# A transformer block on eight cores: the second block of x moves ahead of the queries' weights, and the keys' latents of two blocks are projected first

## The chip, the cores and the metric

The kernel runs on the 8 cores of one Trainium2 chip, each core on one sequence of the batch of eight. A core has a matrix engine (TensorE, PE in the rows; the loading of its stationary operand is PEld), a vector engine (VectorE, DVE), a scalar engine (ScalarE, ACT), GpSimd (POOL) and SyncE (SP), which here only issues transfers. The metric is the device time of the slowest core in microseconds (us); lower is better.

## The reference

For every sequence (2048 tokens, 1024 features) one block of a transformer is computed: attention with latent projections, a residual sum and a layer norm, and then a feed-forward part with fake-quantized weights and another layer norm. The change touches only the first projections of the attention:

```
c_q = x @ W_DQ                       # queries' latents, 256 wide
Qc, Qr = c_q @ W_UQ, rope(c_q @ W_QR)
c_kv = x @ W_DKV                     # keys' latents, 256 wide
Kc, V = c_kv @ W_UK, c_kv @ W_UV
Kr = rope(x @ W_KR)
scores = [Qc, Qr] @ [Kc, Kr].T       # then softmax, @ V, @ W_O
```

## The kernel before, in words

Everything is written out by hand: each engine runs its own list of instructions and waits on counted semaphores. x arrives transposed (features on the partitions) in four blocks of 512 tokens; the first block comes in four pieces of 1024 columns (tile XA, semaphores `d_x0`), the other three in one transfer each (`d_x1`). All weights of this stage, the rotary tables RC and RDm and x itself are loaded by GpSimd's one queue, in the order of the `load` lines in `pool`; the transfers turn f32 into bf16 on their way.

The projections are a list, `groups`, that PE, ACT and DVE all walk in the same order. Group k fills PSUM bank `BK[(k + 4) % 8]`, and PE waits before group k until group k - 8 was taken out of its bank. The kinds are: "kv" (keys' latents: 8 matmuls of 128x512 for each half m, XA with WDKV), "q" (queries' latents, the same with WDQ), "kr" (rotary part of the keys, 8 matmuls with WKR), which together make stage A of a block; and "qr"/"qs" (rotary part of the queries and its swapped twin, WQR), "v" (values, WUV), 2 matmuls each, which make stage B of a block. "pq"/"pk" are the first heads' queries and keys. ACT takes out kv, q and v; DVE takes out kr, qr and qs, multiplying them by the tables. Stage A of blocks 0 and 1 comes first, then B0, A2, B1, A3, B2, B3, and then the attention's scores (line 623). For block 0 PE waits piece by piece for x:

```
            for i in range(8):
                if nb == 0 and i % 2 == 0:
                    e.wait_ge(d_x0[i // 2], 16)
```

and for a later block once, for the whole of it (`d_x1[nb - 1]`), after the wait for the weights of the group. Before its first group DVE spreads the tables over the partitions, three copies of each (lines 1023 and 1026).

Below, "A0" and "A1" are stage A of blocks 0 and 1, "x0" the four pieces of the first block, "x1" the second block.

Of the kernel before, what the change touches and what calls it, by code (L numbers as in the profile page):

```python
# [117 lines left out]
def build():  # L118
    nc = bass.Bass("TRN2", target_bir_lowering=False)

    def din(name, shape):
        return nc.dram_tensor(name, list(shape), F32, kind="ExternalInput")
    xP = din("xP", [128, 8 * S])
# [23 lines left out]
    def at(name, shape, dtype, off):  # L147
        size = shape[1] * mybir.dt.size(dtype)
        assert off % 32 == 0 and base + off + size <= nc.sbuf_top, name
        return nc.alloc_sbuf_tensor_at(name, list(shape), dtype, offset=base + off)  # L150
# [3 lines left out]
    XA = at("XA", [128, 8 * S], BF16, 0)  # L154
# [107 lines left out]
    d_x1 = [sem("d_x1_%d" % i) for i in range(3)]  # L262
# [76 lines left out]


    groups = []
    for stage, nb in (("A", 0), ("A", 1), ("B", 0), ("A", 2), ("B", 1), ("A", 3), ("B", 2), ("B", 3)):
        if stage == "A":
            groups += [("kv", nb, 0), ("kv", nb, 1), ("q", nb, 0), ("q", nb, 1), ("kr", nb, 0)]
            continue
        for g in range(4):
            groups += [("qr", nb, g), ("qs", nb, g), ("v", nb, 2 * g), ("v", nb, 2 * g + 1)]
            if g == 0 and nb >= 2:
                groups += [("pq", nb, 0), ("pk", nb, 0)]
        if nb == 1:  # L350
            groups += [("pq", 0, 0), ("pk", 0, 0), ("pq", 1, 0), ("pk", 1, 0)]
# [165 lines left out]
    def pool(e):  # L517
        def load(dst, src, done):
            e.dma_start(dst, src).then_inc(done, 16)

        load(WDKV[:, :], wDKV[:, :], d_w["dkv"])
        for i in range(4):
            load(XA[:, 1024 * i:1024 * i + 1024], xP[:, 1024 * i:1024 * i + 1024], d_x0[i])
        load(WDQ[:, :], wDQ[:, :], d_w["dq"])
        load(WKR[:, :], wKR[:, :], d_w["kr"])
        load(RC[0:32, :], ropeC[:, :], d_w["rc"])
        load(RDm[0:32, :], ropeD[:, :], d_w["rd"])
        load(XA[:, 4096:8192], xP[:, 4096:8192], d_x1[0])
        load(WQR[:, :], wQR[:, :], d_w["qr"])
        load(WUV[:, :], wUV[:, :], d_w["uv"])  # L530
        load(XA[:, 8192:12288], xP[:, 8192:12288], d_x1[1])
        load(WUQ[:, :], wUQ[:, :], d_w["uq"])
        load(WUK[:, :], wUK[:, :], d_w["uk"])
        load(XA[:, 12288:16384], xP[:, 12288:16384], d_x1[2])
        load(TRI[:, :], trim[:, :], d_w["tri"])
        for ci in range(64):
            mat = wFCr if ci < 32 else wPRr
            j = ci % 32
            if ci >= 4:
                e.wait_ge(s_ax, ci - 3)  # L540
            e.dma_start(STG[:, 1024 * (ci % 4):1024 * (ci % 4) + 1024],
                        mat[128 * j:128 * j + 128, :]).then_inc(d_ax[ci % 4], 16)
            if ci >= 40 and ci % 2 == 0 and ci < 56:
                ds = (ci - 40) // 2
                if ds == 0:
                    e.wait_ge(d_kr[0], 32)
                    e.wait_ge(d_kr[1], 32)
                e.dma_start(WOB[:, 1024 * ds:1024 * ds + 1024],
                            wOr[128 * ds:128 * ds + 128, :]).then_inc(d_wo, 16)

        e.wait_ge(s_kcp, 4 * NPAIR)
        e.wait_ge(s_qcp, 4 * NPAIR)
        e.wait_ge(d_qr[1], 32 * 4)
        for i in range(12):
            nb, o = i // 4, 1024 * (i % 4)
            e.wait_ge(s_qk, NU * (NPAIR - 1) + NU * i // 13)
            e.dma_start(XR[nb][:, o:o + 1024],
                        xP[:, 4096 * nb + o:4096 * nb + o + 1024]).then_inc(d_x2[nb], 16)
        for dst, src in ((AFT, aFCp), (APT, aPRp), (BSF, bFCp), (BSP, bPRp)):
            e.wait_ge(s_qk, NG - 6)  # L560
            e.dma_start(dst[:, :], src[:, :]).then_inc(d_ad, 16)


        for i in range(4):
            o = 1024 * i
            e.wait_ge(s_xt, 2 * i + 2)
            e.dma_start(XR[0][:, o:o + 1024], xP[:, 12288 + o:13312 + o]).then_inc(d_x3[i], 16)
# [735 lines left out]
    with nc.Block("main") as blk:  # L1303
        blk.sync(sp)
        blk.vector(dve)
        blk.scalar(act)
        blk.tensor(pe)
        blk.gpsimd(pool)
# [83 lines left out]
```

## Time and profile before

| | |
|---|---|
| time, median of 3 runs | 1024.65 us (1024.17 to 1024.74) |
| the profiled execution's own time | 1025.31 us |
| its span, slowest core (core 5) | 1023.8 us |
| spans of the other cores | 1021.7 to 1022.9 us |
| PE busy | 939.6 us (92%) |
| ACT busy | 622.9 us (61%) |
| DVE busy | 574.7 us (56%) |
| share of the chain that ended last that is DMA | 4%, of it XA<-xP 2% |
| stage that the change touches | 0 to about 40 us on each core |

Busy shares are means over the whole span; they say that PE carries the kernel, and not what holds it up in its first 40 us. The granted clock of PE is given in parts of its full speed: 1.00 is 2.4 GHz, 0.50 is 1.2 GHz. Times inside a core count from that core's own first instruction.

### The profile page before, as it was taken

How to read it: one execution, taken by the hardware profiler on the slowest of the kernel's cores; microseconds unless marked ns; L12 is line 12 of the kernel's file. 1: busy time of each engine (PE TensorE's matmuls, PEld its weight loads, DVE VectorE, ACT ScalarE, POOL GpSimd, SP SyncE). 2: the span in 40 equal slices, each digit the busy share in tenths (PEclk: the TensorE clock that was granted, in tenths of full speed). 3: DMA queues.
4: the chain of work that ended last, by engine and by line, in shares of the span. 5: the costliest groups of instructions: out<-in, count | busy, mean ns of one | idle time of the engine just before them, and what ended most of it. 6: DMA issues, size and time to landing. Idle time of an engine off the chain costs nothing.

```text
span 1023.8 us, 23204 instructions; the slowest of 8 cores (1021.7 to 1023.8 us)
## 1 busy us (share of the span) xinstructions
PE 939.6 (92%) x8172; PEld 636.9 (62%) x8172; DVE 574.7 (56%) x1161; ACT 622.9 (61%) x944; POOL 64.6 (6%) x113
## 2 busy tenths in 40 slices
PE   4898888898888878999999999999999999999995
PEld 1343444444444444444477888888888887888884
DVE  4459787878889898768998304224051331503213
ACT  1347999999999999978652252443524444253452
POOL 4000111111112111200000000000000000000000
PEclk9999999999999999999999999999999999999998
DMA  9932343443666644995458100000000000100002
GB/s 131 165 96 63 111 128 106 116 131 105 186 175 178 212 152 142 300 242 183 137 160 263 35 1 27 17 15 29 2 33 11 23 21 7 37 2 28 17 12 72
DMA packets 35583, 99.03 MB, mean 97 GB/s; under 512 B 4688, under 2 KB 13136, under 8 KB 35088
## 3 DMA queue, kind: packets, MB, share of 16 engines
q0 software_dynamic: 15504, 52.96, 20.2%
q1 hardware_dynamic: 19968, 44.60, 13.9%
q8 instruction: 69, 1.13, 0.5%
q14 instruction: 42, 0.34, 0.1%
HBM read 97.54 MB, written 8.39 MB: 103 GB/s over the span
## 4 chain that ended last, share of the span: by engine, by line
PE 61%; ACT 14%; DVE 10%; issue 9%; DMA 4%; POOL 0%; ACTq 0%; DVEq 0%; SPq 0%; POOLq 0%
PE PSD L814 17%; PE PSD L789 10%; ACT PT L905 8%; PE PSD L623 7%; PE PS L789 5%; PE BIG L789 5%; DVE QK L1127 3%; DMA XA<-xP 2%; PE PSD L587 2%; PE PSD L635 2%; ACT HH L961 2%; PE PS L814 2%; ACT RD L865 1%; PE PS L657 1%; PE PS L663 1%
## 5 line engine op out<-in xcount | busy, mean ns | idle before, releaser
L905 ACT ACTIVATE PT<-PSD 128x1024 bf16<-128x1024 f32 (+1 forms) x288 | 272.9, 979 | 15.6 <-PE PSD L623 11.2
L814 PE MATMUL PSD<-HH,RTP 128*128 128x256 bf16 x1856 | 214.1, 273 | 2.6 <-ACT HH L961 2.6
L623 PE MATMUL PSD<-QK 96*64 96x512 bf16 (+7 forms) x1280 | 173.4, 351 | 33.4 <-ACT PT L905 16.5
L814 PEld LDWEIGHTS PSD<-HH,RTP 128*128 128x128 bf16 x1856 | 180.3, 98 | 30.5 <-issue 9.7
L623 PEld LDWEIGHTS PSD<-QK 96*64 96x64 bf16 (+1 forms) x1280 | 61.7, 108 | 121.0 <-issue 112.0
L789 PE MATMUL PSD<-XA,RTF 128*128 128x256 bf16 x1104 | 126.2, 273 | 0.4 <-ACT HH L961 0.4
L1146 DVE TENSOR_SCALAR PT<-PT 128x1024 bf16<-128x1024 bf16 (+3 forms) x288 | 107.0, 378 | 31.9 <-ACT PT L905 29.7
L789 PEld LDWEIGHTS PSD<-XA,RTF 128*128 128x128 bf16 x1104 | 106.5, 98 | 15.5 <-issue 2.1
L1252 DVE TENSOR_SCALAR UPt<-PSD,SML 128x256 bf16<-128x256 f32 x8 | 3.9, 483 | 196.6 <-PE PSD L835 196.6
L1263 DVE TENSOR_TENSOR XA<-PTMP,XA 128x256 bf16<-128x256 f32 x64 | 27.2, 425 | 118.6 <-ACT PTMP L970 118.6
L970 ACT ACTIVATE PTMP<-PSD,BPRS,SML 128x256 f32<-128x256 f32 x58 | 32.6, 563 | 99.5 <-PE PSD L819 99.5
L961 ACT ACTIVATE HH<-PSD,BFCS,SML 128x256 bf16<-128x256 f32 x138 | 65.7, 573 | 43.6 <-PE PSD L800 39.7
L1061 DVE TENSOR_REDUCE MXW<-STG 128x1 f32<-128x1024 f32 x64 | 77.5, 1211 | 0.0
L657 PE MATMUL BIG<-PT,VP 128*64 128x512 bf16 (+3 forms) x384 | 70.0, 351 | 5.8 <-DVE XA L1067 5.6
L663 PE MATMUL BIG<-PT,ONES 128*64 128x512 bf16 (+3 forms) x384 | 70.1, 351 | 0.0
L734 PE MATMUL PSD<-XA,WOB 128*128 128x512 bf16 x256 | 60.1, 379 | 0.0
L789 PE MATMUL PS<-XA,RTF 128*128 128x256 bf16 x496 | 59.9, 273 | 0.0
L961 ACT ACTIVATE HH<-PS,BFCS,SML 128x256 bf16<-128x256 f32 x62 | 32.1, 569 | 45.2 <-PE BIG L800 43.3
L1142 DVE SCALAR_TENSOR_TENSOR PT<-PT,TRI 128x256 bf16<-128x256 bf16 (+1 forms) x96 | 48.8, 508 | 8.4 <-ACT PT L905 7.9
L789 PE MATMUL BIG<-XA,RTF 128*128 128x256 bf16 x448 | 53.5, 273 | 0.0
L789 PEld LDWEIGHTS PS<-XA,RTF 128*128 128x128 bf16 x496 | 47.2, 98 | 8.4 <-issue 3.0
L789 PEld LDWEIGHTS BIG<-XA,RTF 128*128 128x128 bf16 x448 | 43.8, 98 | 5.1
(211 smaller groups left out, 1212.9 us busy)
## 6 DMA issues: line engine op xcount, KB each, us to landing
STG<-wFCr POOLq DMA_DIRECT2D x32, 512.0 KB, 3.8
STG<-wPRr POOLq DMA_DIRECT2D x32, 512.0 KB, 4.1
QX<-wFCr SPq DMA_DIRECT2D x20, 512.0 KB, 5.8
STG<-wPRr SPq DMA_DIRECT2D x20, 512.0 KB, 5.3
XR<-xP POOLq DMA_DIRECT2D x16, 512.0 KB, 7.0
out<-OST SPq DMA_DIRECT2D x56, 128.0 KB, 1.9
STG<-wFCr SPq DMA_DIRECT2D x12, 512.0 KB, 8.0
XR<-wPRr SPq DMA_DIRECT2D x10, 512.0 KB, 6.4
```

Source lines behind the costliest of these rows:

```text
L623: mm = e.matmul(PSD[slot][64 * hf:64 * hf + 64, 512 * i + at:512 * i + at + ext], KH[c % 2][i][0:rows, 128 * kt + 64 * hf:128 * kt + 64 * ...
L657: e.matmul(OB[n % 2][64 * i:64 * i + 64, lq:lq + ext], VP[:, o:o + 64], PTB[g % NPT][:, 512 * i + at:512 * i + at + ext], start=first, sto ...
L663: mm = e.matmul(DB[n % 2][64 * i:64 * i + 64, lq:lq + ext], ONES[:, :], PTB[g % NPT][:, 512 * i + at:512 * i + at + ext], start=first, sto ...
L734: mm = e.matmul(BK[s % 4][:, 0:512], WOB[:, 1024 * ds + 128 * hc:1024 * ds + 128 * hc + 128], xa(hc, 512 * nb, 512), start=(hc == 0), stop ...
L789: e.matmul(upb(t, oc), RTF[:, 1024 * oc + 128 * i:1024 * oc + 128 * i + 128], xa(i, TC * t, TC), start=(i == 0 and not (t and oc % 8 >= 4) ...
L814: e.matmul(dnb(t, dc), RTP[dc][:, 128 * f:128 * f + 128], HH[:, TC * f:TC * f + TC], start=(f == 0), stop=False)
L905: e.activation(heads2(PTB[a % NPT], 0, ext), heads2(PSD[j % 2], 0, ext), AF.Exp, scale=ISQ).then_inc(s_exp, 1)
L961: e.activation(HH[:, TC * oc:TC * oc + TC], upb(t, oc), AF.Gelu, bias=BFCS[:, oc:oc + 1], scale=SML[:, 2:3]).then_inc(s_gelu, 1)
L970: e.activation(PTMP[n % 2][:, 0:TC], dnb(t, dc), AF.Identity, bias=BPRS[:, dc:dc + 1], scale=SML[:, 5:6]).then_inc(s_pa, 1)
L1061: e.tensor_reduce(MXW[:, ci:ci + 1], STG[:, 1024 * (ci % 4):1024 * (ci % 4) + 1024], AXX, ALU.max, apply_absolute_value=True).then_inc(s_a ...
L1142: e.scalar_tensor_tensor(heads2(pt, 0, lo), heads2(pt, 0, lo), LO, TRI[:, 0:2 * lo].rearrange("p (h x) -> p h x", h=2), ALU.max, ALU.min). ...
L1146: e.tensor_scalar(heads2(pt, lo, ext), heads2(pt, lo, ext), HI, LO, ALU.min, ALU.max).then_inc(s_clip, 1)
```

## The change

Two lists are written in another order. In `groups`, the four kv groups of blocks 0 and 1 come first, then q and kr of block 0, then q and kr of block 1; from stage B of block 0 on, the list is what it was. In `pool`, the load of x1 moves from behind RDm to behind the last piece of x0, so that WDQ, WKR, RC and RDm come after it. No instruction is added or removed.

```diff
-    for stage, nb in (("A", 0), ("A", 1), ("B", 0), ("A", 2), ("B", 1), ("A", 3), ("B", 2), ("B", 3)):
+    for j in range(2):
+        groups += [("kv", j, 0), ("kv", j, 1)]
+    for j in range(2):
+        groups += [("q", j, 0), ("q", j, 1), ("kr", j, 0)]
+    for stage, nb in (("B", 0), ("A", 2), ("B", 1), ("A", 3), ("B", 2), ("B", 3)):
         if stage == "A":
             groups += [("kv", nb, 0), ("kv", nb, 1), ("q", nb, 0), ("q", nb, 1), ("kr", nb, 0)]
...
         for i in range(4):
             load(XA[:, 1024 * i:1024 * i + 1024], xP[:, 1024 * i:1024 * i + 1024], d_x0[i])
+        load(XA[:, 4096:8192], xP[:, 4096:8192], d_x1[0])
         load(WDQ[:, :], wDQ[:, :], d_w["dq"])
         load(WKR[:, :], wKR[:, :], d_w["kr"])
         load(RC[0:32, :], ropeC[:, :], d_w["rc"])
         load(RDm[0:32, :], ropeD[:, :], d_w["rd"])
-        load(XA[:, 4096:8192], xP[:, 4096:8192], d_x1[0])
         load(WQR[:, :], wQR[:, :], d_w["qr"])
```

On PE, at the program's start, the order before is this (output tile, then the two operands, the shape, and how many in a row):

```order
L587 MATMUL PS<-XA,WDKV 128x512 x16
L587 MATMUL BIG<-XA,WDQ 128x512 x16
L587 MATMUL PSD<-XA,WKR 64x512 x8
L587 MATMUL PSD<-XA,WDKV 128x512 x16
L587 MATMUL PSD<-XA,WDQ 128x512 x8
L587 MATMUL PS<-XA,WDQ 128x512 x8
L587 MATMUL PS<-XA,WKR 64x512 x8
L613 MATMUL BIG<-CQ,WQR 128x512 x4
```

The same place on PE in the changed kernel (its lines from here on are numbered 4 higher):

```order
L591 MATMUL PS<-XA,WDKV 128x512 x16
L591 MATMUL BIG<-XA,WDKV 128x512 x16
L591 MATMUL PSD<-XA,WDQ 128x512 x16
L591 MATMUL PSD<-XA,WKR 64x512 x8
L591 MATMUL PSD<-XA,WDQ 128x512 x8
L591 MATMUL PS<-XA,WDQ 128x512 x8
L591 MATMUL PS<-XA,WKR 64x512 x8
L617 MATMUL BIG<-CQ,WQR 128x512 x4
```

The sixteen matmuls that make the keys' latents of block 1 moved ahead of the 24 that make the queries' latents and the rotary keys of block 0; the last row of each, the first of stage B, uses the same bank as before.

On POOL the loads at the program's start stood like this before:

```order
L519 DMA WDKV<-wDKV 128x2048
L519 DMA XA<-xP 128x1024 x4
L519 DMA WDQ<-wDQ 128x2048
L519 DMA WKR<-wKR 128x512
L519 DMA RC<-ropeC 32x2048
L519 DMA RDm<-ropeD 32x2048
L519 DMA XA<-xP 128x4096
L519 DMA WQR<-wQR 128x2048
L519 DMA WUV<-wUV 128x2048
```

And so they stand in the changed kernel:

```order
L523 DMA WDKV<-wDKV 128x2048
L523 DMA XA<-xP 128x1024 x4
L523 DMA XA<-xP 128x4096
L523 DMA WDQ<-wDQ 128x2048
L523 DMA WKR<-wKR 128x512
L523 DMA RC<-ropeC 32x2048
L523 DMA RDm<-ropeD 32x2048
L523 DMA WQR<-wQR 128x2048
L523 DMA WUV<-wUV 128x2048
```

One transfer passed four; from WQR on, nothing moved.

## Rows read from the trace of the kernel before

**Rows 1.** The page's first line.
```profile
span 1023.8 us, 23204 instructions; the slowest of 8 cores (1021.7 to 1023.8 us)
```

**Rows 2.** Spans and granted clock of the cores, two of eight.
```profile
core 3: 1022.8 us, clock 0.995
...
core 6: 1022.9 us, clock 0.992
```

**Rows 3.** Chain that ended last, core 5, 0 to 40 us: start, length, what.
```profile
6.31 22.70 DMA XA<-xP
```

**Rows 4.** The same chain, 76 to 94 us.
```profile
91.49 0.64 PE PSD L623 x4
```

**Rows 5.** Timeline of PE, core 5: start, length, instructions merged, [idle before <-releaser].
```profile
11.91 1.01 PE L587 MATMUL PS<-XA,WDKV 128*128 128x512 bf16 x2 [11.91 <-DMA XA<-xP]
...
16.88 3.40 PE L587 MATMUL PS<-XA,WDKV 128*128 128x512 bf16 x10 [0.60 <-DMA XA<-xP]
20.11 3.62 PE L587 MATMUL BIG<-XA,WDQ 128*128 128x512 bf16 x16
23.66 1.91 PE L587 MATMUL PSD<-XA,WKR 128*64 128x512 bf16 x8
29.14 5.30 PE L587 MATMUL PSD<-XA,WDKV 128*128 128x512 bf16 x16 [3.57 <-DMA XA<-xP]
...
39.67 1.04 PE L613 MATMUL BIG<-CQ,WQR 128*128 128x512 bf16 x4
```

**Rows 6.** Timeline of POOL, core 5: when three loads are issued.
```profile
4.29 0.59 POOL L519 DMA_DIRECT2D WDQ<-wDQ  x1
...
5.82 0.57 POOL L519 DMA_DIRECT2D RDm<-ropeD  x1
6.31 0.65 POOL L519 DMA_DIRECT2D XA<-xP  x1
```

**Rows 7.** DMA issues, core 5: KB written each, us from issue to landing.
```profile
WDQ<-wDQ POOLq DMA_DIRECT2D x1, 512.0 KB, 15.4
...
XA<-xP POOLq DMA_DIRECT2D x1, 1024.0 KB, 22.7
...
RDm<-ropeD POOLq DMA_DIRECT2D x1, 128.0 KB, 16.1
...
WKR<-wKR POOLq DMA_DIRECT2D x1, 128.0 KB, 15.9
```

**Rows 8.** Timeline of PE, core 3, at the same places.
```profile
17.10 4.43 PE L587 MATMUL PS<-XA,WDKV 128*128 128x512 bf16 x10 [1.23 <-DMA XA<-xP]
21.32 3.92 PE L587 MATMUL BIG<-XA,WDQ 128*128 128x512 bf16 x16
...
29.13 3.61 PE L587 MATMUL PSD<-XA,WDKV 128*128 128x512 bf16 x16 [2.05 <-DMA XA<-xP]
...
37.98 1.04 PE L613 MATMUL BIG<-CQ,WQR 128*128 128x512 bf16 x4
```

**Rows 9.** Timeline of PE, core 2.
```profile
20.16 4.43 PE L587 MATMUL BIG<-XA,WDQ 128*128 128x512 bf16 x16
...
27.67 3.61 PE L587 MATMUL PSD<-XA,WDKV 128*128 128x512 bf16 x16 [1.23 <-DMA XA<-xP]
```

**Rows 10.** Timeline of PE, core 6.
```profile
27.86 3.61 PE L587 MATMUL PSD<-XA,WDKV 128*128 128x512 bf16 x15 [1.97 <-DMA XA<-xP]
```

**Rows 11.** One stretch of core 5: busy (x) PE, PEld, DVE, ACT, POOL; PEclk, DMA, GB/s.
```profile
30.00:31.00 1.00, 1.00 (x3) 0.30 (x2) 0.00 (x0) 0.00 (x0) 0.00 (x0) 0.50 0.93 160
```

**Rows 12.** Timeline of PE, core 5, in the feed-forward part.
```profile
551.83 3.65 PE L814 MATMUL PSD<-HH,RTP 128*128 128x256 bf16 x32
557.04 0.27 PE L753 MATMUL BIG<-XA,ONEM 128*128 128x256 bf16 x1 [1.56 <-DVE XA L1263]
...
557.91 5.32 PE L814 MATMUL PS<-HH,RTP 128*128 128x256 bf16 x32
```

**Rows 13.** Timeline of DVE, core 5: copies of the first rotary table.
```profile
21.23 2.12 DVE L1023 COPY RC<-RC 32x2048 bf16<-32x2048 bf16 x3 [11.13 <-DMA RC<-ropeC]
```

## The prediction

> **What bounds the kernel now.** I began with the spans of the cores: core 5 ends last, at 1023.8 us [rows 1], the others 0.9 us or more before it, cores 6 and 3 next [rows 2]. Then I read the chain that ended last over the first 40 us. Its one long piece that is no engine's work is the transfer of x1, 22.7 us from its issue at 6.31; behind it come PE's matmuls of line 587, at 29.14 [rows 3, 5]. PE and, towards the end, DVE carry the chain on to the attention's first scores at 91.49 [rows 4]. So the second block's landing sets when stage B starts, and whatever stage B's start gains or loses is handed on one to one: all that follows is computing whose loads have landed, or are issued by the computing itself.
>
> The timeline of PE shows what lies ahead of that landing. The first block is eaten piece by piece, with waits for x between; the last ten matmuls of kv run from 16.88, q from 20.11, kr from 23.66 to 25.57, and then PE stands still for 3.57 us until x1 is there [rows 5]. Stage A1 (40 matmuls) starts at 29.14 and stage B at 39.67. On core 3 the same 40 take from 29.13 to 37.98, 8.85 us or 0.221 each [rows 8]. Core 5 needs 10.53 for them, because its first sixteen took 5.30 us instead of 3.61 [rows 5, 8]: the granted clock stands at 0.50, that is 1.2 GHz, in that stretch [rows 11]. It fell behind the wait of 3.57 us. The seven other cores waited less there, 1.23 us on core 2, 1.97 on core 6, 2.05 on core 3, and their sixteen took 3.61: no fall [rows 8 to 10]. That fall cost core 5 1.69 us, and core 5 is the slowest core.
>
> **The change, the loads.** The last piece of x0 has landed at 16.8, just before PE goes on at 16.88 [rows 5]. RDm lands at 5.82 + 16.1 = 21.9 and x1 at 6.31 + 22.7 = 29.0 [rows 6, 7]. The queue delivers in the order of issue, so WDQ, WKR, RC and RDm together hold it for 21.9 - 16.8 = 5.1 us, and x1 alone for 29.0 - 21.9 = 7.1. With x1 in front, it lands at 16.8 + 7.1 = 23.9, which is 5.1 earlier. WDQ took 19.7 - 16.8 = 2.9 (4.29 + 15.4 = 19.7) and now lands at 26.8; RDm lands at 29.0, and from WQR on nothing moves. The bounds of the 7.1: three pieces of x0, a quarter of x1's size each, landed between 11.9 and 16.88, that is 1.66 each and 6.6 for four [rows 5]; on the other side, if x1 had already been flowing while the three small transfers went, only WDQ's 2.9 are certain to be gained, and x1 lands at 29.0 - 2.9 = 26.1. I take 7.1, the difference of two landings of the transfer itself. POOL issues each load in about half a microsecond and is done with x1 long before the queue gets to it; it now issues WDQ half a microsecond later, which a landing at 26.8 hides.
>
> **The change, PE.** Nothing is added, so the question is what is left to do once x1 is there. Before, that was A1, 40 matmuls. Now PE does the sixteen of kv for block 0, has nothing else that it could do, and waits for x1; behind the landing stand 64: kv of block 1, and q and kr of both blocks. The 24 that moved behind the landing cost 24 x 0.221 = 5.3 us. They filled the wait before. So the landing comes 5.1 us sooner and 5.3 us of work are put behind it: +0.2 us, and nothing gained. The wait stays as long as it was: kv of block 0 ends at 16.88 + 3.40 = 20.3 on core 5, x1 lands at 23.9, a wait of 3.6 where there were 3.57.
>
> Stage B would then start at 23.9 + 64 x 0.221 = 38.0 if all of it ran at 2.4 GHz, at 39.7 with one loss of 1.69, and at 41.4 with two, against 39.67 [rows 5].
>
> **The clock is the term that decides.** At the start of the kernel the matmuls are slow: on core 3 the ten from 17.10 take 4.43 us, 0.44 each, twice the 0.22 of stage A1, and two of the sixteen of q are still slow (3.92 instead of 3.62) [rows 8]. On core 2 about four of q are slow (4.43) [rows 9]. On core 5 only about five of the ten were (3.40) [rows 5]. (For this first stretch the profile lists a granted clock of 1.00; I go by the durations.) So the clock rises between 19 and 22 us. Before, on every core it had risen by the middle of q, the slow matmuls cost nothing since the wait for x1 absorbed them, and PE went into that wait after 8.7 us of unbroken work (core 5, 16.88 to 25.57). Now the unbroken work ahead of the wait is 3.4 us on core 5 and 4.4 on core 3, it ends about when the clock would have risen, and after it comes a wait of 3.6 us on core 5 and some 2.5 on core 3 (21.5 to 29.1 - 5.1 = 24.0). Two things can then go wrong on each core: the clock has not risen before the wait, or it falls behind it. That a shorter wait is enough for a fall is seen in the feed-forward part: there PE waits 1.56 us, and the 32 matmuls from 557.91 take 5.32 us where the 32 before took 3.65, again 1.67 more [rows 12]. Either way the loss is no longer hidden, as 64 matmuls stand behind the landing.
>
> The Trainium skill, page "TensorE: Matmul & The Clock Gate", Part 1, "What's actually happening", holds that the slow clock is where PE starts, and that the number of slow matmuls at the start of one and the same kernel varies from run to run (it names 6, 11 and 14). By it the loss would move by 8 x 0.22 = 1.8 us from one run to the next, as an estimate from the page's counts. The trace agrees, within one run: about 5 slow ones on core 5, 14 on core 2.
>
> **The sum.** I make it for the cores that ended close behind core 5. Core 3 (1022.8) and core 6 (1022.9) lost nothing behind the wait before [rows 2, 8, 10]; with +0.2 and one loss of 1.7 they end at 1024.7 and 1024.8. Core 5 had its loss already and gets +0.2: 1024.0. So the slowest core goes from 1023.8 to 1024.8, +1.0. On the profiled execution's 1025.31 that is 1026.3; the median of the three runs lies 0.66 below that execution, and by the same amount I put the changed kernel at **1025.7 us**. Where all cores keep the clock, the slowest is core 6 at 1022.9 + 0.2 = 1023.1, 0.7 below core 5 now: 1025.31 - 0.7 - 0.66 = 1024.0.
>
> **Edits that cost nothing.** The copies of the tables on DVE take 4.2 us and wait for RC, for which they waited until 21.2 before [rows 13]; it now lands 7.1 later, at 28.3, and they are done at 32.5. The first kr group ends on PE at 23.9 + 40 x 0.221 = 32.7, so DVE is ready about when it is wanted. Were it 2 us late, nothing would wait: its bank is wanted again by the fifteenth group, in stage B, after 38. The kv groups of block 1 do not wait for WDQ any more, and q of block 0 does, at 23.9 + 3.5 = 27.4 against a landing at 26.8; that cover is 0.6 us thin, and if WDQ came 1 us later it would cost 0.4. WKR landed 1.0 after WDQ and has 3.5 us more. DVE takes out the second kr when stage B starts, as before.
>
> **The rivals.**
> - *The clock is up and stays up* (0.14). The first 3.4 us of work are enough, and the waits do no harm, as they did none before on seven cores. 1024.0, or 1023.6 if x1 also takes only 6.6. Against it: eight cores would all have to be spared.
> - *Slower: the clock stays at 1.2 GHz from the start, over the wait, and on* (0.15). A core goes into the wait with the low clock and needs a second stretch to rise, so that 16 matmuls or more are slow: 2 x 1.7. With core 6: 1022.9 + 0.2 + 3.4 = 1026.5, +2.7 on the profiled span, 1027.4. It decides where the sixteen kv matmuls end before the clock rises, which core 2 shows as possible [rows 9].
> - *x1 lands later than I worked out* (0.06), at up to 26.1. Then +2.2 on all cores; with the forecast's losses 1027.9.
> - *The whole 5.1 us are gained* (0.03), if the projections behind the landing were not what stage B waits for. 1019.6. The chain says they are [rows 3].
> - *The forecast*, one loss on a core that decides: 0.60. The remaining 0.02 is for what I don't see.
>
> **How the numbers follow.** About 0.2% (2 us) is what a measurement of this kernel can tell from no change. The forecast (+0.1%) and the first rival (-0.1%) lie inside it. Slower takes two thirds of the second rival, most of the third and a small tail of the forecast, 0.16; faster the fourth and a little of the first, 0.05; same 0.79. The range reaches from 1023.6 (clock kept, x1 at its quick bound) to 1027.4 (two losses); it leaves out the third and fourth rival and the tails.
>
> **What the changed profile would show.** x1 landing near 23.9 and PE waiting for it from about 20.3 (step one); the first matmul of stage B at 38.2 on core 3 without a loss (37.98 + 0.2), 1.7 more with one, and nowhere over 2 us earlier (step two); sixteen kv matmuls of block 1 that take more than 3.61 us on several cores (the clock); no wait of PE for WDQ over 0.5 us; DVE's first rotary keys at 32.7 or later with nobody waiting. I am wrong if stage B starts over 2 us earlier on cores whose clock is whole, if PE waits for WDQ or WKR, or if stage B's start moves and the scores' start does not move with it.

## The result

The changed kernel takes 1026.25 us (median), the kernel before beside it 1024.71; the ratio is 1.0016, 95% interval 1.0008 to 1.0023. (In some executions of either kernel part of the cores run several per cent longer at a lower clock; all ratios here leave those executions out.) It is slower by about 1.6 us, inside the 0.2% that I had called no change, and the forecast was 1025.7. A second set of runs on another occasion (below, `after_again`) gave 1.0014 (1.0005 to 1.0023).

The profiled execution of the changed kernel took 1028.10 us, 1.85 more than the median. Core 6 ends last there, at 1026.6, 2.4 us behind the next. It has a wait of 2.31 us in the feed-forward part, at the end of a chain that starts with a weight transfer, and no other core of this execution and none of the kernel before waits that long at this place:

```profile
567.88 0.37 PE L757 MATMUL BIG<-XA,ONEM 128*128 128x256 bf16 x1 [2.31 <-DVE XA L1267]
```

I take this for chance; that the change has no part in it is not shown. So I compare the stretch up to the scores, core by core, and not its span.

The chain that ended last, first 42 us, core 6 (start, length, what), answers to [rows 3]:

```profile
4.29 18.49 DMA XA<-xP
...
22.92 6.35 PE BIG L591 x16
29.27 7.13 PE PSD L591 x32
```

x1 is still what the chain passes through, now at 22.8 (core 6) instead of 29.0 (core 5, before). Behind it the sixteen matmuls of the keys' latents of block 1 take 6.35 us, and this is the new thing. The timeline of PE on the same core, which answers to [rows 5]:

```profile
16.22 3.31 PE L591 MATMUL PS<-XA,WDKV 128*128 128x512 bf16 x10 [0.60 <-DMA XA<-xP]
22.92 6.35 PE L591 MATMUL BIG<-XA,WDKV 128*128 128x512 bf16 x16 [3.40 <-DMA XA<-xP]
29.11 3.62 PE L591 MATMUL PSD<-XA,WDQ 128*128 128x512 bf16 x16
32.65 1.91 PE L591 MATMUL PSD<-XA,WKR 128*64 128x512 bf16 x8
...
39.90 1.04 PE L617 MATMUL BIG<-CQ,WQR 128*128 128x512 bf16 x4
```

The clock in it, in stretches of 1 us (busy and count of PE, PEld, DVE, ACT and POOL, then PEclk, DMA, GB/s), where [rows 11] showed one stretch of before:

```profile
20.00:21.00 1.00, 0.00 (x0) 0.00 (x0) 0.00 (x0) 0.20 (x1) 0.00 (x0) 1.00 0.88 143
21.00:22.00 1.00, 0.00 (x0) 0.00 (x0) 0.00 (x0) 0.00 (x0) 0.00 (x0) 0.83 0.84 143
22.00:23.00 1.00, 0.08 (x1) 0.11 (x2) 0.00 (x0) 0.00 (x0) 0.00 (x0) 0.50 1.12 201
...
27.00:28.00 1.00, 1.00 (x4) 0.30 (x3) 0.35 (x1) 0.17 (x1) 0.00 (x0) 0.50 1.03 180
28.00:29.00 1.00, 1.00 (x5) 0.47 (x4) 0.97 (x2) 0.00 (x0) 0.00 (x0) 0.76 1.19 205
29.00:30.00 1.00, 1.00 (x7) 0.42 (x5) 0.94 (x3) 0.58 (x1) 0.00 (x0) 1.00 0.99 139
```

The clock had been up at the end of block 0 (the last ten matmuls of its keys' latents, "the ten" from here on, took 3.31), it fell to 1.2 GHz in the wait of 3.40 us, between 21 and 22 us, and came back only past 28. Core 1 is the other kind: there it was not up before the wait, the ten took 4.42, and the sixteen behind a wait of 1.65 us still started slow.

```profile
16.96 4.42 PE L591 MATMUL PS<-XA,WDKV 128*128 128x512 bf16 x10 [1.16 <-DMA XA<-xP]
23.03 4.99 PE L591 MATMUL BIG<-XA,WDKV 128*128 128x512 bf16 x16 [1.65 <-DMA XA<-xP]
```

Three cores are of the first kind (3, 4 and 6: the ten took 3.25 to 3.66, and the granted clock is listed at 0.50 behind the wait), four of the second (0, 1, 5 and 7: the ten took 4.42, and no fall is listed). Core 2 was spared, although it had the same ten (4.42) and nearly the same wait as core 1:

```profile
22.96 3.61 PE L591 MATMUL BIG<-XA,WDKV 128*128 128x512 bf16 x16 [1.61 <-DMA XA<-xP]
...
37.21 1.04 PE L617 MATMUL BIG<-CQ,WQR 128*128 128x512 bf16 x4
```

Read off in this way on all eight cores:

| | before | changed |
|---|---|---|
| x1's first matmul, mean of 8 cores | 28.44 | 22.32 |
| its sixteen matmuls over 3.61 us | 1 core of 8 (5.30) | 7 cores of 8 (4.97 to 6.57) |
| mean of these sixteen | 3.82 | 5.45 |
| stage B starts, mean (range) | 37.49 (36.5 to 39.7) | 38.40 (37.1 to 40.1) |
| first scores, mean (range) | 89.31 (88.3 to 91.5) | 90.22 (88.9 to 92.0) |

Stage B starts 0.91 us later in the mean, and so do the scores: 0.91. The terms add up: x1 is 6.1 us sooner, 24 matmuls (5.4) stand behind it, and the slow clock takes 5.45 - 3.82 = 1.6: -6.1 + 5.4 + 1.6 = +0.9. The time grew by 1.6 and not 0.9. That it is the time of the slowest core explains little of this: over the executions that the ratios use, `after_again` beside the kernel before, the mean of the eight cores' spans grew by 1.2 us (1021.2 to 1022.4) and the longest span by 1.4. What is left is that the table compares one execution of each kernel, and such executions differ: the mean of the spans is 1022.55 in the profiled execution of the kernel before and 1021.2 over those of the ratio.

### The profile page after: what moved, and what is told of

Same layout as the page of the kernel before. It is cut to its first block, busy times and chain, and to the rows that moved or that the text cites. A ratio compares the mean times of both kernels' runs of the same rounds, so it can differ in the third digit from the quotient of the medians.

```text
span 1026.6 us, 23204 instructions; the slowest of 8 cores (1022.0 to 1026.6 us)
## 1 busy us (share of the span) xinstructions
PE 940.8 (92%) x8172; PEld 636.7 (62%) x8172; DVE 574.7 (56%) x1161; ACT 622.5 (61%) x944; POOL 64.6 (6%) x113
## 4 chain that ended last, share of the span: by engine, by line
PE 60%; ACT 14%; DVE 10%; issue 9%; DMA 5%; ACTq 0%; SPq 0%; DVEq 0%; POOL 0%; POOLq 0%
PE PSD L818 17%; PE PSD L793 10%; ACT PT L909 8%; PE PSD L627 7%; PE PS L793 5%; PE BIG L793 5%; DVE QK L1131 3%; DMA STG<-wPRr 2%; PE PSD L591 2%; PE PSD L639 2%; DMA XA<-xP 2%; ACT HH L965 2%; ACT RD L869 1%; PE PS L667 1%; PE PS L661 1%
```

## The experiments

Each time is a median of 5 to 13 runs beside runs of the kernel before on the same chip (1025.5, 1025.0 and 1024.6 us in the three sets), and what counts is the ratio. "B" is the mean over the eight cores of the start of stage B in the one profiled execution (before: 37.49, changed: 38.40).

**Half of the change alone.** First only the load of x1 is moved:

```diff
+        load(XA[:, 4096:8192], xP[:, 4096:8192], d_x1[0])
         load(WDQ[:, :], wDQ[:, :], d_w["dq"])
...
         load(RDm[0:32, :], ropeD[:, :], d_w["rd"])
-        load(XA[:, 4096:8192], xP[:, 4096:8192], d_x1[0])
```

> Only the load of x1 is moved in front of WDQ; the order of the projections is that of before. Theory (a trade: what lands sooner is paid by work that is put behind a landing): PE ends the keys' latents of block 0 at about 20 and then waits for WDQ, which lands near 26.8 instead of 19.7; behind it stand 64 matmuls, 14.1 us, so stage B starts near 40.9 where it started at 38.0 on a core without a clock loss: about +3 us, +4 to +5 on a core whose clock falls in that wait of 6 us or was not up. In all 1028 to 1030. Rival (the order of the loads alone makes the changed kernel slower, the projections' order is neutral): as slow as the changed kernel, about +1.5.

Measured: 1030.68 us, ratio 1.0049 (1.0037 to 1.0061), B 42.25. PE stands still until WDQ is there, here on core 5:

```profile
15.96 4.43 PE L587 MATMUL PS<-XA,WDKV 128*128 128x512 bf16 x10 [1.17 <-DMA XA<-xP]
25.61 6.06 PE L587 MATMUL BIG<-XA,WDQ 128*128 128x512 bf16 x16 [5.22 <-DMA WDQ<-wDQ]
```

Then only the order of the projections:

```diff
-    for stage, nb in (("A", 0), ("A", 1), ("B", 0), ("A", 2), ("B", 1), ("A", 3), ("B", 2), ("B", 3)):
+    for j in range(2):
+        groups += [("kv", j, 0), ("kv", j, 1)]
+    for j in range(2):
+        groups += [("q", j, 0), ("q", j, 1), ("kr", j, 0)]
+    for stage, nb in (("B", 0), ("A", 2), ("B", 1), ("A", 3), ("B", 2), ("B", 3)):
```

> Only the order of the projections is changed; the loads stay as before, x1 behind RDm. Theory (a trade): PE ends the keys' latents of block 0 at about 20 and waits for x1 until 28 to 29, then has 64 matmuls left: stage B near 43.1 instead of 38.0, +5.3 us, and +1.7 more where the clock falls in a wait of 8 us, which should be every core: 1029.5 to 1032. The two halves of the change alone are then both slower than both together. Rival (the projections' order costs nothing by itself): within 1 us of before.

Measured: 1032.84 us, ratio 1.0074 (1.0061 to 1.0087), B 44.35. Core 5:

```profile
15.96 3.72 PE L591 MATMUL PS<-XA,WDKV 128*128 128x512 bf16 x10 [1.11 <-DMA XA<-xP]
27.42 6.10 PE L591 MATMUL BIG<-XA,WDKV 128*128 128x512 bf16 x16 [7.74 <-DMA XA<-xP]
```

Each half is far slower than both together (+4.8 and +6.9 us in B, +5.0 and +7.6 in the time), so the two edits pay for each other: the loads' order without the projections' waits for WDQ, the projections' without the loads' waits for x1. That is the trade. Both also show the fall of the clock in a longer wait: on core 5 the granted clock is 0.50 from 24 us on in the one and from 23 us on in the other, well before the landing.

**The clock, by keeping PE busy.** Matmuls on a tile of zeros into a bank that is idle then, where PE waits; they add work and change no result. 24 stand ahead of the first group, 6 ahead of each further piece of x0, and 15 (14 on the kernel before) ahead of the keys' latents of block 1.

```diff
+        def busy(n):
+            for _ in range(n):
+                e.matmul(BK[3][:, 0:512], KEEP[:, 0:128], KEEP[:, :], start=True, stop=True)
+        busy(24)
...
+                if (kind, nb, m) == ("kv", 1, 0):
+                    busy(15)
...
                     if nb == 0 and i % 2 == 0:
+                        if kind == "kv" and m == 0 and i:
+                            busy(6)
```

> The changed kernel with matmuls on a tile of zeros into an idle bank wherever PE waits in the first 24 us: 24 before the first piece of x, 6 before each further piece, 15 before the keys' latents of block 1. They change no result. Theory (the clock is the whole of the slowdown): every core's matmuls on x run at 2.4 GHz, the sixteen of block 1 take 3.6 us instead of 5.0 to 6.6, stage B starts 1.3 to 3 us sooner than in the changed kernel, at the landing of x1 plus 14.1, and the time falls by 1 to 2 us, to between 1024.2 and 1025.3. Rival (the new order itself costs something, a bank or an eviction): the time stays within 0.5 us of the changed kernel's 1026.3.

Measured: 1025.68 us beside 1025.51, ratio 0.9999 (0.9989 to 1.0008), B 36.95. The slowdown is gone. On all eight cores the sixteen take 3.61 or 3.62. On cores 3 and 5 the zeros did more than fill waits: the last ten matmuls of block 0 start only at 18.1 and 18.2 us there, and the sixteen follow the zeros without a wait, at 23.5 and 23.6.

> The kernel before with the same matmuls on zeros (24 before the first piece, 6 before each further piece, 14 before the keys' latents of block 1). Theory: only one core in eight lost anything here, so stage B starts as before but for that, and the time is 0 to 0.8 us under before's, 1023.9 to 1024.7; it is within 0.5 us of the changed kernel with the same matmuls. Rival (a busy PE at the start helps in itself, or the changed kernel has another cost): the two busy kernels lie over 1 us apart.

Measured: 1025.43 us, ratio 0.9992 (0.9969 to 1.0014), B 37.53, not distinguishable from before, nor from the changed kernel with the same matmuls. With the clock whole, the two orders are even in the time; in B the changed order is 0.6 us sooner (36.95 against 37.53). A kernel with zeros also spends 0.2 to 0.3 us more outside the cores' spans than the others (the time less the longest span is 1.8 us in the mean and not 1.5), so its time is that much too long for this comparison with the kernel before.

**Which part of the clock's loss.** The same on the changed kernel with the zeros only ahead of and between the pieces of x0 (24, 6, 6, 6), then only in the wait for x1 (6), and the changed kernel itself beside them. For the first, against the kernel with all zeros:

```diff
-                if (kind, nb, m) == ("kv", 1, 0):
-                    busy(15)
```

> The changed kernel with matmuls on zeros only ahead of and between the pieces of x0 (24, then 6 each time), none in the wait for x1. The clock is then up at the end of the keys' latents of block 0 on nearly all cores, but PE ends them about 1 us sooner and waits 3.4 to 4.2 us for x1. If the fall in the wait is what costs, the sixteen of block 1 still take 5.0 to 5.3 us on most cores and stage B starts no more than 0.5 us sooner than in the changed kernel (mean of the cores 37.9 to 38.4). If the slow start is what costs, they take 3.6 on most cores and stage B starts near 37.0.

Measured: 1026.88 us, ratio 1.0020 (1.0011 to 1.0029), B 38.98, later than in the changed kernel. The timeline of PE, core 6:

```profile
15.64 2.32 PE L601 MATMUL PS<-XA,WDKV 128*128 128x512 bf16 x10
21.75 6.37 PE L601 MATMUL BIG<-XA,WDKV 128*128 128x512 bf16 x16 [3.80 <-DMA XA<-xP]
```

The ten now run at full clock (2.32 us), PE is done sooner, waits longer (3.8 to 4.3 us on the eight cores), and on all eight the clock falls: 5.30 to 6.40 for the sixteen. The expectation had stage B at 37.9 to 38.4 if the fall was what costs; it came later still.

For the second:

```diff
-        busy(24)
...
-                    busy(15)
+                    busy(6)
...
-                        if kind == "kv" and m == 0 and i:
-                            busy(6)
```

> The changed kernel with matmuls on zeros only in the wait for x1 (6), none before. The start is as slow as in the changed kernel. If the fall or the missing rise in the wait is what costs, the unbroken work ahead of x1 is 1.3 to 2.6 us longer, the clock is up when x1 lands, and the sixteen of block 1 take 3.6 to 4.4 us on most cores: stage B near 37.2 in the mean. If the slow start costs by itself, nothing changes: 38.4.

Measured: 1024.29 us, ratio 0.9997 (0.9988 to 1.0006), B 36.59. Core 7:

```profile
16.64 3.82 PE L600 MATMUL PS<-XA,WDKV 128*128 128x512 bf16 x10 [0.86 <-DMA XA<-xP]
20.30 1.46 PE L580 MATMUL PSD<-KEEP 128*128 128x512 bf16 x6
22.52 3.61 PE L600 MATMUL BIG<-XA,WDKV 128*128 128x512 bf16 x16 [0.76 <-DMA XA<-xP]
```

Six matmuls on zeros, 1.46 to 1.66 us of work, and the sixteen take 3.61 on all eight cores though the start is as slow as ever (the ten take 3.63 to 4.43). On seven of the eight a wait of 0.4 to 1.8 us is left behind the zeros.

> The changed kernel once more, beside the two with half of the matmuls on zeros and on the same chip: 1 to 2 us over before, and the sixteen matmuls of block 1 slower than 3.61 us on at least five of the eight cores.

Measured: 1026.03 us, ratio 1.0014 (1.0005 to 1.0023), B 38.22; the sixteen take 4.91 to 6.20 on all eight cores. So what costs is what the clock does over the wait for x1; a slow start costs nothing as long as PE is not left standing behind it.

**x1 in four pieces, in its old and in its new place.** In both kernels:

```diff
-        load(XA[:, 4096:8192], xP[:, 4096:8192], d_x1[0])
+        for i in range(4):
+            o = 4096 + 1024 * i
+            load(XA[:, o:o + 1024], xP[:, o:o + 1024], d_xp[i])
...
+                    if nb == 1 and i % 2 == 0:
+                        e.wait_ge(d_xp[i // 2], 16)
```

> The kernel before with x1 loaded in four pieces in its old place behind RDm, and PE waiting for them piece by piece as it does for x0; nothing else. Theory (what counts is how much of PE's work has to stand behind the last byte of x1): the eight matmuls of the first half of the keys' latents run while the rest lands, the first piece near 23.7, so 34 stand behind the landing instead of 40: stage B 6 x 0.22 = 1.3 us sooner, near 36.6 on a late core, and no wait over 2 us is left: 1.0 to 1.6 us under before. Rival (the landing of x1 is not what stage B waits for, or four loads land later than one): within 0.5 us of before.

Measured: 1023.93 us, ratio 0.9993 (0.9984 to 1.0002), B 36.24. Stage B came 1.25 us sooner, as worked out; the time moved 0.7 to 1.1 us, at the edge of what is told apart.

> The changed kernel with x1 in four pieces in its new place. Theory: the keys' latents of block 1 then start on the first piece, near 18.6, without the wait of 2 to 3.6 us, and end near 25.9; PE waits about 1 us for WDQ (26.8) and has 48 matmuls left, 10.6 us: stage B near 37.4 where the changed kernel has 38.2 without a clock loss, and the loss of about 1.3 us is gone or smaller as PE works through: 1.5 to 2.2 us under the changed kernel, 0 to 0.7 under before. Rival (the loss of clock is from the slow start, not from the wait): the sixteen or the queries' latents still run slow, and it stays within 0.7 us of the changed kernel.

Measured: 1024.43 us, ratio 0.9997 (0.9987 to 1.0006), B 36.58, 1.8 us sooner than in the changed kernel. The long wait is gone and so is the loss, as with the zeros, but this run alone could not tell the two apart: six of the sixteen now also run while x1 still lands.

**All groups of stage A1 from each piece.** On the kernel before, with x1 in pieces in its old place: five groups side by side in five banks. Both halves of the keys' latents of block 0 are fed from each piece of x0 in the same way.

```diff
+        def side_by_side(ks):
...
+            for i in range(8):
+                for k in ks:
...
+                    if i % 2 == 0:
+                        e.wait_ge((d_xp if nb else d_x0)[i // 2], 16)
+                    mm = e.matmul(BK[(k + 4) % 8][0:cols, 0:512],
...
+        side_by_side(range(0, 2))
...
+                if (kind, m) == ("kv", 0):
+                    side_by_side(range(k, k + 5))
```

> x1 in four pieces in its old place, and all five groups of stage A1 fed from each piece in turn in five banks (and both halves of the keys' latents of block 0 from each piece of x0). Theory: 10 matmuls instead of 40 stand behind x1's last piece, so stage A1 ends near 31.3 and the next landings take over: WQR at 31.6, WUV at 34.4, x2 at 41.5, which stage A2 used at 46.8 before. Stage B0 starts 5 to 6 us sooner, the scores 4 to 5.3 us sooner, and the time falls to 4 to 5.3 us under before's. Rival (the start is not on the path, or the clock falls in the new waits for WUV and x2): 0 to 3 us under before's.

Measured: 1023.08 us, ratio 0.9981 (0.9972 to 0.9990), B 35.86. Faster, but by 1.9 us and not 4 to 5.3. The number lies in the rival's range (0 to 3), but not for the rival's reasons: both lines of the expectation had left out that PE itself then is the bound. Core 5:

```profile
20.67 4.94 PE L617 MATMUL BIG<-XA,WDQ 128*128 128x512 bf16 x16 [2.40 <-DMA WDQ<-wDQ]
25.55 1.91 PE L617 MATMUL PSD<-XA,WKR 128*64 128x512 bf16 x8
27.39 0.61 PE L589 MATMUL PSD<-XA,WDKV 128*128 128x512 bf16 x2
27.84 0.38 PE L589 MATMUL PSD<-XA,WDQ 128*128 128x512 bf16 x1
28.05 0.38 PE L589 MATMUL PS<-XA,WDQ 128*128 128x512 bf16 x1
28.36 0.40 PE L589 MATMUL PS<-XA,WKR 128*64 128x512 bf16 x1
28.70 0.60 PE L589 MATMUL PSD<-XA,WDKV 128*128 128x512 bf16 x2
```

PE works without a wait from WDQ's landing on; 64 matmuls stand behind it. So what the clock loses in the wait for WDQ now counts: on cores 4, 5 and 7 the sixteen of the queries' latents take 5.30, 4.94 and 5.30 us, on the others 3.61. And a round of five takes 28.70 - 27.39 = 1.31 us, 0.26 a matmul instead of 0.22: from the start of the 128-column matmul ahead of the narrow one (WKR) to the next round pass 0.65 us where two starts take 0.43.

> The kernel with all five groups fed from each piece, and matmuls on zeros in an idle bank: 24 before the first piece of x0, 4 before each further one. Theory (the clock costs something only where work stands behind a landing): the slow matmuls of the start are absorbed by the waits for WDQ and x1 here, so it is within 0.5 us of the same kernel without them. Rival (a slow start costs time in any order): 1 us or more under it.

Measured: 1024.06 us, ratio 0.9993 (0.9984 to 1.0002), B 35.14. Stage B came 0.7 us sooner than without the zeros, of which 0.6 is the clock in the wait for WDQ: the sixteen behind it now take 3.61 on all eight cores. The time is 1.0 us later; the intervals overlap, and this settles no more than that the slow start did not cost 1 us of the total here.

With four groups side by side, the rotary keys behind them:

```diff
-                    side_by_side(range(k, k + 5))
-                continue
+                    side_by_side(range(k, k + 4))
+                if kind != "kr":
+                    continue
```

> As the kernel that feeds five groups of block 1 from each piece of x1, but only four (both halves of the keys' and of the queries' latents); the rotary keys' eight matmuls follow in one go. In the five-group kernel a round of five matmuls took 1.30 us, 0.26 each, and the chain no longer held x1 but PE's own work behind WDQ's landing: 64 matmuls from 19.7 to 20.7. Theory (PE's own work bounds it, and the change to the 64-column weights and back is what makes a round of five slow): a round of four takes 0.87, the 32 take 7.0 and the rotary keys 1.8, so stage B starts 1.4 to 1.6 us sooner than with five groups, near 34.4 in the mean of the cores, 3 us before the kernel before: 1021.5 to 1022.5 where before has 1025. Rival (every change of bank costs, not the narrow weights): a round of four takes 1.04 or more, and the time is that of five groups within 0.5 us.

Measured: 1022.26 us, ratio 0.9976 (0.9968 to 0.9985), B 33.80. A round of four, core 4:

```profile
27.97 0.59 PE L589 MATMUL PSD<-XA,WDKV 128*128 128x512 bf16 x2
28.41 0.38 PE L589 MATMUL PSD<-XA,WDQ 128*128 128x512 bf16 x1
28.62 0.38 PE L589 MATMUL PS<-XA,WDQ 128*128 128x512 bf16 x1
28.84 0.59 PE L589 MATMUL PSD<-XA,WDKV 128*128 128x512 bf16 x2
...
31.52 1.91 PE L620 MATMUL PS<-XA,WKR 128*64 128x512 bf16 x8
33.37 1.04 PE L646 MATMUL BIG<-CQ,WQR 128*128 128x512 bf16 x4
34.72 1.02 PE L646 MATMUL PSD<-WUV,CKV 128*128 128x512 bf16 x4 [0.31 <-DMA WUV<-wUV]
...
41.93 3.40 PE L620 MATMUL BIG<-XA,WDKV 128*128 128x512 bf16 x15 [1.01 <-DMA XA<-xP]
```

A round takes 0.87 us, four times 0.22, with a change of bank at every matmul; so changing banks costs nothing, and the narrow weights were what made the five slow. Stage B starts 3.7 us before that of the kernel before, the scores 3.4 us (85.94 in the mean), since the next landings now hold PE up, WUV for 0.3 us and x2 for 1.0 us on this core. 2.4 us are left in the time. In the profiled executions the mean of the cores' spans moved by 2.9 (1022.55 to 1019.61), so 0.4 us goes between the scores and the end; where the rest goes is open. This version beats both kernels: before by 0.24%, and the changed one, 1.0014 beside it, by 0.4%.

## Why the prediction was right

- *The trade.* Right in kind, with one term mis-sized. I had +0.2 us from a landing 5.1 us sooner against 5.3 us of work behind it. The work measured 5.4 (core 2, which lost no clock: 22.96 to 37.21, 14.25 for 64, where 40 took 8.84 before). The landing was mis-sized: from the ten's start to x1's first matmul pass 6.2 us in the mean of the eight cores (5.6 to 6.7), and not 7.1. The 7.1 is core 5's, and even the quick bound of 6.6 from the pieces of x0 was too long for most cores. So the trade alone was a gain of 0.3 to 0.7 us (5.7 to 6.1 against 5.4; 0.4 of the 6.1 is x0 having landed sooner in this execution) and not a loss of 0.2. `loads_only` and `groups_only` show both sides of it.
- *The clock as the term that decides.* Right, and shown: with it whole the slowdown is gone (`after_busy` 0.9999, `after_busy_wait` 0.9997 beside `after_again` 1.0014). I had put one loss of 1.7 us on the cores that decide; it was 1.4 to 3.0 on seven of eight. The mis-sized landing and the larger loss nearly cancel, and that is luck.
- *Of the two mishaps* that I named together, a clock not yet up and a clock that falls, both occur (four cores and three). What I had not seen is that curing the first alone makes it worse: it lengthens the wait. The feed-forward part was a weaker sign than I made of it: on core 5 the clock fell behind 1.56 us, but core 1 waited 1.84 at the same place (557 us) and its 32 matmuls took 3.65. And my counts of slow matmuls, 5 on core 5 and 14 on core 2, leave out the six ahead of the ten, which are slow on every core (1.01 us a pair, 0.59 in `after_busy`).
- *The shift is handed on one to one.* Right: B and the scores move by +0.91 and +0.91, +4.76 and +4.76, +6.86 and +6.86 (changed, `loads_only`, `groups_only`). In the mean of the cores it reaches the end nearly whole: the mean of the spans moves by +0.8, +4.4 and +6.7.
- *The free edits.* DVE's copies ended at 31.9 on core 6 and DVE then waited for PE to finish the rotary keys until 34.67; no wait for WDQ or WKR on PE. Right.

```profile
29.80 2.11 DVE L1030 COPY RDm<-RDm 32x2048 bf16<-32x2048 bf16 x3
34.67 0.68 DVE L1044 TENSOR_TENSOR RT<-PSD,RC 32x512 bf16<-32x512 f32 x1 [2.76 <-PE PSD L591]
```

- *The sum over cores* (core 3 or 6 next to core 5): right in size, +1.0 forecast against +1.6, but not in its working. It takes the order of the cores for given, and there is none: over the 13 executions of the changed kernel behind the 1.0016, each of the eight cores is the slowest once or twice, and in the profiled one core 6 is, with that wait of its own. A small slip besides: the quick case of the first rival comes to 1023.5 and not 1023.6.

## What to carry to other kernels

Where a stage waits for a landing, count the work that must stand behind the last byte, not the time of the landing: bringing a transfer forward gains nothing when the work that used to fill the wait moves behind it. What gains is to cut the transfer and feed every consumer from each piece, wide weights with wide, until the engine's own work is the bound. And moving work out from in front of a wait can also cost clock behind it, as on seven of eight cores here: look at the durations of the first matmuls behind the wait on all cores, and, if they are slow, a few matmuls on zeros inside the wait are the test.

## What the runs showed of the hardware

- In the kernel before, 8.7 to 10.5 us of work with no wait lay ahead of the wait for x1, and the clock fell on none of the seven cores that waited 1.2 to 2.7 us, only on the one that waited 3.57 (granted clock 0.50 there). In the changed kernel 3.3 to 4.4 us lay ahead, and behind waits of 1.2 to 3.4 us seven of eight cores ran slow: on three the clock fell, on four it had not risen yet. A wait's length alone does not tell: behind 1.61 us core 2 ran its sixteen in 3.61, behind 1.65 us core 1 took 4.99, with the same ten matmuls of 4.42 us ahead of both.
- A load of 1 MB of bf16 (2 MB of f32 read), on all eight cores at once, took 5.6 to 6.7 us in front of WDQ, from PE's first matmul behind the load before it to PE's first behind its own; behind RDm it took 7.1 on core 5, from landing to landing.
- The granted clock that the profile lists is no guide at the program's start: it says 1.00 at 17 us on core 5 of the changed kernel, where matmuls of 512 columns take twice as long as later (4.42 us for ten).
- A matmul with 64-column weights between 128-column ones added 0.44 us to a round (1.31 us for five, 0.87 for four), twice what a matmul takes otherwise; eight of them in one go took 1.91 us with the last one's full length, 0.23 each from start to start (31.52 to 33.37).
